# Unread identity products in the idle places of TensorE's instruction list, four transformer blocks on one core

## What was changed

Whenever TensorE is free in the scheduler's model and no step can start, the scheduler adds up the work that it put on TensorE in the last 3400 ns of modelled time, with weights by kind of step (0.5 for `row32`, 0.6 for products of the cross attentions, 0.05 for the modulations). If the sum is under 0.45 of that time and a bank is free, it appends a `warm` step: one bf16 matmul of the 128x128 identity with four copies of itself, 512 columns, into the free bank, over which later steps write. Nothing reads it. The model counts 216 ns for it, and 95 ns more if the tiling before was another. The bank's last readers are waited for as for any step. Steps that become ready meanwhile start after it, so the order of the steps behind it can move too.

A second part would put a matmul beside a narrow score step on the other rows, if the same sum is under `COMPANY`. With `COMPANY = 0.0` that condition is never true.

```diff
+LOOK_BACK, WARM_NS = 3400.0, 216.0
+LIVELY = 0.45
+COMPANY = 0.0
...
+def array_work(st, ns):
+
+    if st.kind in ("mods", "fold"):
+        return 0.05 * ns
+    if st.mode == "row32":
+        return (0.75 if st.beside is not None else 0.5) * st.ns
+    if st.a is not None and st.a.cross and st.kind in ("scores", "values", "norm", "v"):
+        return 0.6 * st.ns
+    return st.ns
...
+    def liveliness():
+
+        work = 0.0
+        for start, end, amount in reversed(lived):
+            if end <= now - LOOK_BACK:
+                break
+            work += amount * min(1.0, (end - now + LOOK_BACK) / max(1.0, end - start))
+        return work / LOOK_BACK
...
+            if best is None and eng == "pe" and now >= max(row_free) and liveliness() < LIVELY:
+                spot = [b for b in range(BANKS) if is_free(bank_state[b], "pe")]
+                if spot and lived:
+                    st = Step("warm", "pe", 0.0, WARM_NS, [])
+                    st.bank, st.n, st.start = spot[-1], sum_kind(pl, "warm"), now
+                    st.bank_after = list(bank_state[st.bank][1])
+                    st.end = free["pe"] = now + WARM_NS + (SWITCH_NS if mode != "full" else 0)
+                    mode = "full"
+                    lived.append((now, st.end, WARM_NS))
+                    order["pe"].append(st)
+                    push(st.end)
+                continue
...
+            if eng == "pe":
+                lived.append((st.start, st.end, array_work(st, ns)))
...
+                    if kind == "warm":
+                        last = nc.tensor.matmul(bank(st).rearrange("p (k c) -> p k c", c=P), ident[:],
+                                                ident[:].unsqueeze(1).broadcast_to([P, 4, P]), start=True, stop=True)
```

More of the change, by code:

```diff
@@ L119, in __init__ @@
         self.bank, self.bank_after, self.frees, self.slot_after = None, [], [], []
-        self.of = None
+        self.beside, self.beside_after = None, []
 FIRST_SOONER = [0.0]
@@ L728, in schedule @@
     waiting = {"max": 0, "scores": 0}
-    row_free = [0.0, 0.0]
+    row_free, lived = [0.0, 0.0], []
     events, now, left = [0.0], 0.0, len(pl.steps)
@@ L864, in schedule @@
             free[eng] = st.end
+            if eng == "pe" and mode == "row32" and (kind == "scores" or kind == "max" and not st.a.cross) and row_free[1 - st.p] <= st.start \
+                    and liveliness() < COMPANY:
+                spots = [b for b in range(BANKS) if is_free(bank_state[b], "pe") and not spot <= b < spot + 2]
+                spots.sort(key=lambda b: is_free(bank_state[b ^ 1], "pe"))
+                if spots:
+                    st.beside = spots[0]
+                    row_free[1 - st.p] = st.end
+                    st.beside_after = list(bank_state[st.beside][1])
+            if eng == "pe":
+                lived.append((st.start, st.end, array_work(st, ns)))
             if eng == "pe" and mode == "row32":
@@ L1211, in _ @@
                             pe.wait_ge(*done(x))
-                    if kind == "mods":
+                    if st.beside is not None:
+                        for x in st.beside_after:
+                            if fresh("pe", x):
+                                pe.wait_ge(*done(x))
+                        rows = slice(64 - 64 * st.p, 96 - 64 * st.p)
+                        nc.tensor.matmul(banks[:, st.beside, :].rearrange("p (k c) -> p k c", c=P), ident[rows, :],
+                                         ident[rows, :].unsqueeze(1).broadcast_to([32, 4, P]), start=True, stop=True)
+                    if kind == "warm":
+                        last = nc.tensor.matmul(bank(st).rearrange("p (k c) -> p k c", c=P), ident[:],
+                                                ident[:].unsqueeze(1).broadcast_to([P, 4, P]), start=True, stop=True)
+                    elif kind == "mods":
                         if st.chunk:
```

## What the kernel has to compute

```python
for L in range(4):                       # four blocks, each with its own weights, x is (4, 512, 128)
    h = ada_layernorm(x, cond)           # shift and scale come from cond
    x = x + attention(h, h)              # 16 heads, 512 keys; head width 64 (L0, L2) or 8 (L1, L3)
    h = ada_layernorm(x, cond)
    x = x + attention(h, context)        # 16 heads, 77 keys
    h = ada_layernorm(x, cond)
    x = x + feed_forward(h)              # 128 -> 512 -> 128, gated in L1 and L2
```

## Baseline

| what | before |
|---|---|
| median of the runs | 2181.78 us |
| profiled execution, its own time | 2197.05 us |
| its span | 2195.3 us, 34205 instructions |
| mean granted TensorE clock | 0.967 |
| TensorE matmul busy | 2057.6 us, 94% |
| VectorE busy | 1386.0 us, 63% |
| ScalarE busy | 1218.4 us, 56% |
| GpSimd busy | 645.9 us, 29% |
| chain that ended last | TensorE 55%, VectorE 8%, ScalarE 6%, issue 2% |

### One profiled run, no edit

The page is one execution under the profiler, slowest core; times in us unless marked ns, Lnnn a source line. Parts: engine busy times, 40 slices in busy tenths (PEclk is TensorE's granted clock), DMA queues, the critical chain, the costliest instruction groups (busy, mean ns, idle before and its releaser), DMA issues.

```text
span 2195.3 us, 34205 instructions
## 1 busy us (share of the span) xinstructions
PE 2057.6 (94%) x14330; PEld 747.3 (34%) x14330; DVE 1386.0 (63%) x1878; ACT 1218.4 (56%) x1535; POOL 645.9 (29%) x368
## 2 busy tenths in 40 slices
PE   6999999999999988888899999999999998888897
PEld 3333333333444322223333333333344442222232
DVE  5877787776776678875464445444344447887642
ACT  2444444444566577667664444444455555776775
POOL 2566666667222000000013545444520000000000
PEclk8999999999999899889999999999999999998998
DMA  7000000000100100000000000000000000000000
GB/s 194 1 1 1 1 1 1 1 1 1 40 1 1 47 10 1 1 1 1 1 15 1 1 1 1 1 1 1 1 1 1 1 1 0 1 1 1 1 5 15
DMA packets 29866, 19.76 MB, mean 9 GB/s; under 512 B 21072, under 2 KB 26896, under 8 KB 29200
## 3 DMA queue, kind: packets, MB, share of 16 engines
q1 hardware_dynamic: 29280, 15.47, 2.8%
q10 hardware_dynamic: 432, 2.10, 0.2%
HBM read 16.51 MB, written 1.05 MB: 8 GB/s over the span
## 4 chain that ended last, share of the span: by engine, by line
PE 55%; DVE 8%; ACT 6%; issue 2%; POOLq 0%; POOL 0%; DVEq 0%; ACTq 0%
PE banks L1352 8%; PE banks L1375 7%; PE banks L1332 6%; PE banks L1383 6%; DVE neg_max L1761 5%; PE banks L1267 5%; PE banks L1428 4%; PE banks L1410 4%; ACT probs L1575 3%; PE banks L1435 2%; PE banks L1250 2%; PE banks L1255 2%; PE banks L1392 2%; PE banks L1358 2%; PE banks L1312 1%
## 5 line engine op out<-in xcount | busy, mean ns | idle before, releaser
L1761 DVE TENSOR_REDUCE neg_max<-banks 128x2 f32<-128x1024 f32 (+1 forms) x640 | 711.4, 1134 | 328.4 <-PE banks L1332 327.4
L1575 ACT ACTIVATE probs<-banks 128x1024 f32<-128x1024 f32 (+1 forms) x640 | 643.6, 1022 | 419.0 <-PE banks L1358 305.9
L1873 POOL TENSOR_TENSOR probs<-probs 128x1024 f32<-128x1024 f32 x192 | 462.0, 2431 | 336.6 <-PE banks L1375 284.1
L1352 PE MATMUL banks<-qk 64*128 64x512 bf16 (+1 forms) x2048 | 313.4, 386 | 41.5 <-DVE neg_max L1761 19.6
L1332 PE MATMUL banks<-qk 64*128 64x512 bf16 (+1 forms) x2048 | 303.1, 387 | 22.5 <-DVE neg_max L1761 9.5
L1375 PE MATMUL banks<-probs,vs 128*32 128x512 f32 x2048 | 246.0, 598 | 0.5 <-ACT probs L1575 0.3
L1877 POOL TENSOR_TENSOR heads_out<-heads_out,recip 128x512 f32<-128x512 f32 x32 | 40.6, 1268 | 699.2 <-ACT recip L1593 699.2
L1863 POOL TENSOR_TENSOR rope_buf<-rope_buf 128x512 f32<-128x512 f32 (+1 forms) x104 | 128.4, 1253 | 245.0 <-DVE rope_buf L1712 245.0
L1352 PEld LDWEIGHTS banks<-qk 64*128 64x128 bf16 (+1 forms) x2048 | 87.0, 94 | 332.9 <-issue 105.3
L1332 PEld LDWEIGHTS banks<-qk 64*128 64x128 bf16 (+1 forms) x2048 | 91.7, 94 | 211.6 <-issue 53.6
L1383 PE MATMUL banks<-probs,vs 128*32 128x512 f32 x1024 | 149.5, 659 | 1.3 <-ACT probs L1575 0.9
(11 more groups left out here) (164 smaller groups left out, 2378.5 us busy)
## 6 DMA issues: line engine op xcount, KB each, us to landing
wide_cross<-cross_in SPq DMA_DIRECT2D x2, 1536.0 KB, 7.3
region<-kept_in SPq DMA_DIRECT2D x2, 768.0 KB, 4.3
wide_self<-self_in SPq DMA_DIRECT2D x1, 1536.0 KB, 6.6
wide_self<-self_in ACTq DMA_DIRECT2D x1, 1024.0 KB, 5.0
xs<-x_in SPq DMA_DIRECT2D x4, 256.0 KB, 6.6
wide_self<-self_in SPq DMA_DIRECT2D x16, 64.0 KB, 5.9
wide_cross<-cross_in SPq DMA_DIRECT2D x16, 64.0 KB, 6.9
out<-xs SPq DMA_DIRECT2D x4, 256.0 KB, 2.4
```

The lines of the kernel that those rows point to most:

```text
L1352: last = nc.tensor.matmul(banks[0:nk, st.bank + j, :], k_side(G, st.p, kl)[rows, lo:lo + nk], q_side(G, st.p, ql)[rows, :], start=n == 0, ...
L1575: last = nc.scalar.activation(probs[0:a.nk, st.slot, :, :], banks[0:a.nk, st.fill.bank:st.fill.bank + 2, :], ACT.Exp, scale=a.scale)
L1761: last = nc.vector.tensor_reduce(to, src, AXIS_X, ALU.max, negate=True)
L1873: last = nc.gpsimd.tensor_tensor(so_far, so_far, probs[:, G.probs[st.p, st.t].slot, :, :], ALU.add)
```

## Measured

The edit saved 0.77% of the run time.

The kernel with the fillers takes 2175.48 us (median of 8 runs, 2167.37 to 2176.34). The kernel before took 2194.93 us in the 8 runs beside it (2178.12 to 2196.74). The ratio is 0.9923, with a 95% interval of 0.9896 to 0.995: faster, by 0.77%.

A forecast was written before the change was run, and what follows sets the result against it. TensorE was taken to bound most of the program, with low-clock gaps costing 61 us; half lifted shows about 30 us, less some 7 us for late fillers, so 23 to 27 us less: 2156 us, range 2128 to 2190 us.

The forecast's parts named there:

- the time from which it subtracted the gain: Whole program: 2181.78 us, the median of three runs, from which about 23 to 27 us was taken to reach 2156 us.
- the share of the lifted clock that would show as time: Start, narrow blocks and end: all but a few us of the lift shows as time, about 30 us.
- faster by over 1%: Whole kernel: the outcome given a chance of 0.54, beside 0.33 for within 1% and 0.13 for slower by over 1%.
- half of the low stretches would be lifted: Start, first narrow block and end: fillers would lift half of the stretches whose clock shortfall sums to 61 us.
- The end: Last 215 us, clock 0.89: eight feed-forward products take 6.33 us near the end, against 3.70 us at the higher level.
- VectorE and ScalarE are heavily loaded in the narrow blocks: Narrow block: VectorE at 164 and ScalarE at 154 of 220 us turn part of a faster TensorE into waiting.
- what fillers cost: Where TensorE is in truth late: perhaps 20 or 30 fillers at 0.2 to 0.3 us, some 7 us back.
- the shifted order costs more waits: TensorE without gaps: several hundred misplaced fillers and shifted steps, 150 at 0.39 us, give about 2210 us; slower by over 1%: 0.13.

## Afterwards

### Why the prediction was right in its direction and too large in its size

**The main cause: the granted clock.** 105 products that nobody reads (the fillers) raised TensorE's mean clock from 0.967 to 0.982 in the profiled executions, and the kernel went from 2194.93 to 2175.48 us (ratio 0.9923). Each engine has a fixed list of steps; the fillers' modelled time also gave these lists a new order. With the fillers left out of the new lists the ratio to the kernel before was 1.0003; with fillers in the old, unchanged lists it was 0.9885; and with fillers of 4 columns in place of 512, in the old lists, it was 0.9989. So the gain is the clock's, and the clock is held by the work that the products do on the array.

The prediction, 2156 us, was 19.5 us too low. Two of its steps failed: the time from which it subtracted the gain (13 of the 19.5 us), and the share of the lifted clock that would show as time (24 us by the estimate below, where it let 30 us show). It gave "faster by over 1%" a chance of 0.54; what came, a change within 1%, had 0.33.

**Right: where it acts, and that half of the low stretches would be lifted.** The prediction summed the shortfall (the full-speed time that the lower clock takes away, (1 - clock) x time) of the start, the first narrow block and the end to 61 us and took half of it as lifted, 30 us. Those stretches went from 61 to 28 us, and the whole span from 72.4 to 39.1 us: 33.3 us less. The end was read rightly too: eight products of the last feed-forward took 6.33 us on the chain before and 3.71 us after.

**Wrong: that all but a few us of the lift would show.** The kernel before shows the price of the clock by itself, since its executions differ in their clock: a span of 2193.6 us goes with 0.968 and one of 2175.9 us with 0.979. That is 17.7 us for a shortfall of 0.032 x 2193.6 = 70.2 against 0.021 x 2175.9 = 45.7 us, thus 0.72 us for one. (A straight line through the 31 executions beside the experiments, with clocks of 0.965 to 0.979, gives 0.68.) By this estimate the 33.3 us are worth 24 us, where the prediction let 30 us show; the profiled executions differ by 21.1 us. The traces show the loss as waiting. With the fillers left out of the count, TensorE's products were busy for 2057.6 us before and 2027.7 us after, 29.9 us less; but the time in which none of them ran, idle or under a filler, rose from 137.7 to 146.5 us. The prediction had named the reason, that VectorE and ScalarE are heavily loaded in the narrow blocks (VectorE for 164 of 220 us there), but put it at a few us. Which engine each of the added waits was for, no run separates.

The Trainium skill's page "TensorE: Matmul & The Clock Gate" (Terms) puts the penalty of the lower clock at the throttled time times the part of the clock that is missing, which is the shortfall itself. The runs here give about 0.7 of it, so in this kernel, where TensorE also waits for others, the page's figure is too large.

**Wrong: the time from which the gain was subtracted.** The prediction took the shortfall from an execution profiled at 2197.05 us and subtracted the gain from 2181.78 us, the median of three runs. These do not go with the same clock: in later executions of the same kernel, times of 2180.7 to 2181.6 us go with 0.977 or 0.978, and times of 2194 to 2197.4 us with 0.967 to 0.970. An execution of 2181.78 us thus had, by its time, already part of what the fillers bring. The median of eight runs was 2194.93 us, and that is 13 of the 19.5 us between the predicted and the measured time.

**About right: what fillers cost.** The prediction allowed 7 us for 20 or 30 fillers that fall where TensorE is late. In 39 of the 72 places where fillers stand, the next product starts with no wait behind them. By the 0.72, about 3 us are missing in the changed kernel (24 - 21.1), and about 4 with the fillers in the old lists (48.6 us lifted, thus 35, and 31.1 measured). Emitting each filler twice shows where this ends: the shortfall fell by another 39.1 - 23.9 = 15.2 us, which should have given 11 us, but the median rose by 1.5 us to 2176.99. The 105 further products cost about 12 us by this estimate, 0.12 us each, where each further one in a row takes 0.21 us (seven take 1.67 us, one alone 0.38). So the first set of fillers was nearly free by this estimate, and the second was not.

**The other way that the prediction named, that the shifted order costs more waits, holds in part.** Its 2210 us went with several hundred fillers, 150 of them at their full price; there were 105. But fillers in the old lists took 2164.24 us (four runs) and in the new lists 2175.48 us, and the ranges do not meet (2162.62 to 2165.98, 2167.37 to 2176.34). Part of this is the steps: the new lists without fillers stood at 2190.2 us at a clock of 0.974, where the estimate puts the old ones at about 2184. The other part is the clock: six of the eight runs after the change have 0.982 to 0.986, and the two with 0.989 and 0.990 have spans of 2165.7 and 2165.6 us, close to the 2164.2 us of the old lists with fillers at 0.989. In the profiled execution the new lists left 20 us of the first narrow block, from 1002 us, at the lower level, and without the fillers they left as long a stretch there, from 1013 us; the old lists with fillers kept that block at 0.98. How the 11 us divide between steps and clock stays open: the two readings, some 6 us and under 2 us for the steps, differ, and the fillers do not stand in quite the same places in the two lists.

### What to carry to other kernels

Where TensorE's granted clock is below full in stretches with small gaps, products that nobody reads can hold it up; here the 105 of them were almost free, and 105 more cost what they gave. The clock's shortfall is worth less than itself in time (about 0.7 here), since TensorE then waits more for the other engines. Fillers that did not move the real steps of the fixed lists reached 0.9885, and those that did 0.9923; how much of that difference is the steps is open. Before a time is predicted from a profile, compare the clock of the profiled execution with that of the median run.

### What was not expected of the hardware

The clock fell without a long wait: in the kernel before it dropped at about 872 us, in a run of products on 32 rows of the array. In the 3.8 us ahead of the last line of the timeline TensorE was idle for 2.2 us, in three waits of which the longest was 1.13 us (TensorE's timeline, start, us, what, idle before; then the stretches of 1 us, with the clock behind the five engines):

```profile
868.72 0.39 PE L1352 MATMUL banks<-qk 32*128 32x512 bf16 x2 [1.13 <-DVE neg_max L1761]
868.72 0.39 PE L1332 MATMUL banks<-qk 32*128 32x512 bf16 x2
869.85 0.39 PE L1352 MATMUL banks<-qk 32*128 32x512 bf16 x2 [0.74 <-DVE neg_max L1761]
870.28 0.39 PE L1332 MATMUL banks<-qk 32*128 32x512 bf16 x2
870.98 0.39 PE L1352 MATMUL banks<-qk 32*128 32x512 bf16 x2 [0.30 <-DVE neg_max L1761]
871.35 1.34 PE L1383 MATMUL banks<-probs,vs 128*32 128x512 f32 x8
```

```profile
871.00:872.00 1.00, 1.00 (x10) 0.23 (x10) 1.00 (x2) 0.83 (x2) 0.00 (x0) 1.00 0.00 0
872.00:873.00 1.00, 1.00 (x8) 0.13 (x6) 0.65 (x2) 0.49 (x1) 0.00 (x0) 0.51 0.00 0
```

And the same program does not get the same clock each time: from 0.965 to 0.979 over the 31 executions of the kernel before beside the experiments, with times from 2200.2 to 2177.7 us.
